# The constant of the one-hot comparisons moves from SBUF to PSUM in a graph layer

**Profiler page.** One profiled execution on the slowest core, in us unless ns is written; L12 is line 12 of the kernel. 1 busy time (PEld: TensorE's weight loads), 2 busy tenths in 40 slices (PEclk: granted clock), 3 DMA queues, 4 the chain that ended last, 5 costly groups with the idle time before them and its releaser, 6 DMA issues. The chain is left out here.

```text
span 1442.4 us, 10213 instructions
## 1 busy us (share of the span) xinstructions
PE 436.4 (30%) x1903; PEld 269.3 (19%) x1903; DVE 798.8 (55%) x1639; ACT 156.2 (11%) x450; POOL 885.6 (61%) x841
## 2 busy tenths in 40 slices
PE   4998756521111212121211112121211111120296
PEld 2554433310010101010100101010101001010175
DVE  6913999855454545545454545455454545455465
ACT  1222222100000000000000000000000000000056
POOL 0000000177777777777777777777777777777574
PEclk9999555555555555555555555555555555555599
DMA  3222110256566565656565665656565655655556
GB/s 89 71 71 72 36 36 18 75 180 206 186 200 200 195 205 188 203 191 205 184 203 183 206 199 189 208 194 200 194 204 183 204 196 190 202 191 195 169 159 190
DMA packets 79707, 240.50 MB, mean 167 GB/s; under 512 B 17822, under 2 KB 24971, under 8 KB 79691
## 3 DMA queue, kind: packets, MB, share of 16 engines
q0 software_dynamic: 39984, 109.24, 26.4%
q1 hardware_dynamic: 39706, 131.09, 25.2%
HBM read 124.30 MB, written 115.95 MB: 167 GB/s over the span
## 5 line engine op out<-in xcount | busy, mean ns | idle before, releaser
L364 POOL DMA_INDIRECT ring<-h_rows,nbr_now x782 | 835.1, 1068 | 500.0 <-ACT nbr_now L606 262.1
L893 DVE SCALAR_TENSOR_TENSOR runmax<-runmax,same_now,ring 128x256 f32<-128x256 f32 x782 | 381.0, 487 | 523.0 <-DMA ring<-h_rows,nbr_now 501.6
L512 PE MATMUL tp<-hot_i,hot_p 128*128 128x50 bf16 x782 | 40.9, 218 | 820.0 <-DVE hot_i L870 820.0
L512 PEld LDWEIGHTS tp<-hot_i,hot_p 128*128 128x128 bf16 x782 | 34.8, 119 | 852.2 <-DVE hot_i L870 852.2
L868 DVE TENSOR_TENSOR hot_p<-iota,node_p 128x2176 bf16<-128x2176 bf16 x46 | 111.4, 2422 | 4.9 <-issue 4.3
L492 PE MATMUL mm_ps<-w_cat,xt 128*125 128x256 f32 x200 | 103.5, 671 | 23.0 <-ACT xt L417 23.0
L697 DVE TENSOR_TENSOR ring<-ring 128x256 f32<-128x256 f32 (+5 forms) x238 | 105.1, 442 | 3.5
L698 DVE TENSOR_TENSOR ring<-ring 128x256 f32<-128x256 f32 (+5 forms) x238 | 104.5, 439 | 0.0
L406 PE MATMUL mm_ps<-w_cat,xt 128*125 128x256 f32 x200 | 93.9, 620 | 0.6
L417 ACT COPY xt<-xt_ps 128x250 f32<-128x250 f32 x150 | 55.3, 369 | 349.6 <-PE xt_ps L388 300.3
L606 ACT COPY nbr_now<-nbr 128x17 int32 (+1 forms) x46 | 9.4, 207 | 643.2 <-DVE runmax L893 643.2
(11 more groups left out here) (109 smaller groups left out, 364.0 us busy)
## 6 DMA issues: line engine op xcount, KB each, us to landing
running_max<-runmax SPq DMA_DIRECT2D x92, 640.0 KB
running_max<-runmax SPq DMA_DIRECT2D x46, 512.0 KB
running_max<-runmax SPq DMA_DIRECT2D x46, 384.0 KB, 3.1
ring<-h_rows,nbr_now POOLq DMA_INDIRECT x782, 2.9
x_again<-in_x SPq DMA_DIRECT2D x50, 125.0 KB
runmax<-in_x SPq DMA_DIRECT2D x10, 560.0 KB
h_rows<-runmax SPq DMA_DIRECT2D x10, 560.0 KB
out_y<-base SPq DMA_DIRECT2D x10, 560.0 KB
```

Source lines behind the costliest of these rows:

```text
L364: pool.indirect_dma_start(ring[:, h * HR + r, :], None, h_dram, bass.IndirectOffsetOnAxis(ap=nbr_now[:, h, r:r + 1], axis=0)).then_inc(s_r ...
L512: ins = pe.matmul(cnt_ps, hot_p[:, h, r, :], hot_i[:, h, r, :], start=False, stop=False, skip_group_check=True)
L893: dve.scalar_tensor_tensor(out=runmax[:, slot, :], in0=runmax[:, slot - 1 if slot else 2 * HR - 1, :], scalar=same_now[:, h, r:r + 1], in1 ...
```

**Starting point.**

- time, median of 3 runs (lowest, highest): 1447.07 us (1446.24, 1447.42)
- the profiled execution, first to last instruction: 1442.4 us
- GpSimd busy: 885.6 us (61%), 841 instructions
- VectorE busy: 798.8 us (55%), 1639 instructions
- TensorE busy with matmuls: 436.4 us (30%), 1903 instructions
- ScalarE busy: 156.2 us (11%), 450 instructions
- DMA busy share, 300 to 700 us: 0.60, at 197 GB/s

**Task.**

```python
neighbors_repr = relu(x[dst] @ fc_w + fc_b)
aggregated = maximum(segment_max(neighbors_repr, src, 6250), 0.0)
y = x + concatenate([x, aggregated], axis=1) @ weights_matrix
out = layernorm(y)
```

**Change tried.** The row of numbers is no longer copied by GpSimd into a bf16 buffer in SBUF. ScalarE copies it from the loaded constants to a free part of a PSUM bank, as f32, and both comparisons read it there. `node_p`, `node_i` and the outputs stay bf16 in SBUF.

```diff
-        iota = sb("iota", [P, P], BF16)
...
+        iota_ps = bp[:, D:D + P]
...
+        s_iota = sem("iota_in_psum")
...
-            pool.tensor_copy(iota[:, :], cst[:, C_IOTA:C_IOTA + P])
             pool.memset(eps[:, :], EPS).then_inc(s_wcat, 1)
...
+            act.wait_ge(s_consts, 16)
+            act.copy(iota_ps, cst[:, C_IOTA:C_IOTA + P]).then_inc(s_iota, 1)
             for s in range(2):
                 h_evacuate(act, group_tiles(s, s))
...
-            dve.wait_ge(s_wcat, 1)
+            dve.wait_ge(s_iota, 1)
...
-                dve.tensor_tensor(hot_p[:, h, :, :], iota[:, :].unsqueeze(1).to_broadcast([P, HR, P]),
+                dve.tensor_tensor(hot_p[:, h, :, :], iota_ps.unsqueeze(1).to_broadcast([P, HR, P]),
                                   node_p[:, bass.ds(t0, HR)].unsqueeze(2).to_broadcast([P, HR, P]), ALU.is_equal)
-                dve.tensor_tensor(hot_i[:, h, :, :], iota[:, 0:NT].unsqueeze(1).to_broadcast([P, HR, NT]),
+                dve.tensor_tensor(hot_i[:, h, :, :], iota_ps[:, 0:NT].unsqueeze(1).to_broadcast([P, HR, NT]),
                                   node_i[:, bass.ds(t0, HR)].unsqueeze(2).to_broadcast([P, HR, NT]),
```

**After the run.** New time over old: 0.9447, so faster.

The changed kernel takes 1364.72 us (median; 1362.6 to 1367.47) against 1446.65 us before: 82 us less by these medians. The ratio of the runs is 0.9447, 95% interval [0.9424, 0.947]; that is 80 us, 77 to 83.

What follows compares the result with a forecast made beforehand. GpSimd's 782 gathers, issued one after the other, were taken to bound the kernel from about 281 to 1354 us. Of 46 x 1.89 = 87 us of holds, 82 were counted as gain, giving 1365 us, range 1352 to 1392 us.

Steps and rivals of the forecast that it cites:

- GpSimd's pace bounds the stage: From about 281 to 1354 us, 782 gathers issued one after the other bound the kernel; GpSimd's 1.25 us pace stays.
- two operands in SBUF are what holds it: At hot_p, two SBUF inputs hold GpSimd's gather until the comparison ends; leaving one frees it, 87 us if the hold goes.
- The size: Over the 46 half bodies, 46 x 1.89 = 87 us of holds, of which 82 us were taken as gain.
- differences of phase: The held gather's phase differs from half to half, one reason to take 82 of the 87 us.
- other stretched gather: Another gather in the cited rows, 1.14 us long, said to have another cause than the hold beside hot_p.
- forecast way to end slower: hot_p's length or output holds GpSimd; PSUM operand adds 0.1 us per comparison, 46 x 0.1 us, about 1452 us; slower 0.04.

**Why the prediction was right.**

**The main cause, stated outright.** The gathers of 128 rows that GpSimd issues one after the other set the pace of the longest stage, and 46 times in it VectorE ran a comparison that read two operands from SBUF for 2.42 us. Each held one gather that began inside it: that gather did not go on until the comparison was over and ended 0.82 us after it, with 2.0 to 3.2 us instead of 0.95. With one operand in PSUM the comparison takes as long as before (2421 against 2422 ns), and all 92 gathers that begin in it take 0.95 us. The gathers' busy time fell from 835.1 to 755.2 us, 79.9 of the 82 us gained.

**That GpSimd's pace bounds the stage, right.** Between two gathers GpSimd paused for 0.30 us and no more, 237.9 us in all both before and after, so what the gathers gained reached the end: the last one starts 82.0 us earlier, and VectorE's wait for gathered rows fell by 82.2 us (501.6 to 419.4). DMA, at a busy share of 0.65 instead of 0.60, did not become the limit.

**That two operands in SBUF are what holds it, right, and now shown.** The rows before the change could not tell this from the operand's type. With the row as f32 but in SBUF the kernel took 1445.97 us beside 1445.95 before: the type is not it. With the first operand left in SBUF and the second one of the long comparison in PSUM it took 1382.01 us, as with only the first operand of that comparison moved (1382.86 us): which operand leaves does not matter. Nor does it seem to be the operand in PSUM as such that frees the gather: in the tail of the kernel before, nine gathers begin inside a `bn_stats`, which has one operand in SBUF and none in PSUM, and take 0.94 to 0.95 us.

The Trainium skill, SBUF — State Buffer, section "Who interferes with whom", says that a VectorE instruction with two SBUF inputs contends with a GpSimd instruction that reads SBUF, and one with at most one SBUF input, outside the 2-port modes, does not. These runs agree with both halves, for this comparison; the prediction had left out the condition on the modes. The same section infers that descriptor generation, needing the write interface, escapes `tensor_tensor`. Here a gather, which takes its row numbers from a tile in SBUF, is held at its start, but the last 0.82 us of all 46 held gathers ran beside the short comparison, which was also a `tensor_tensor` with two operands in SBUF, and took no longer for it. That does not contradict the inference; which step of a gather is held no run here shows.

**The size, right, and to the microsecond by luck.** The forecast was 82 us, and 82 is the difference of the medians; by the ratio it is 80 us, with 77 to 83 us as the interval. The sum was 46 times a hold of 1.89 us, read off one gather, which makes 87, less 5 us for differences of phase that were not worked out. The 46 held gathers of the trace before lost 78.1 us, 1.70 us each. It is less than 1.89 since the gather's place within the comparison differs from half to half: one begun 0.06 us into it took 3.18 us, one begun 1.17 us into it 2.08 us. The other gathers lost 1.8 us less than before, which makes the 79.9. The 2 us beyond these are not of this cause: the first gather started 2.2 us earlier, and in the kernel with the short comparison alone moved, whose time did not change, it also started 1.7 us earlier than in the one before. The prediction's other stretched gather, of 1.14 us, which it put down to another cause, ended 0.82 us after an instruction of the running maximum, so it looks like the same hold by another instruction; the change leaves it alone, and the sum lost nothing by it.

**The short comparison was passed over, and that proved harmless.** The sum counted only the long one. With the short one alone moved to PSUM the kernel took 1446.28 us, ratio 0.9996 [0.9987, 1.0006]: before the change it cost nothing, since a gather released by the long comparison is still at work when the short one (1.03 us) runs, and the next begins too late to be held: none of the 782 begins inside it. With the long one alone moved, the short one takes over the holding, and the gathers take 17.2 us more than with both moved. So both had to move for the full gain.

**The forecast way to end slower did not come.** It was that the comparison's length or its output holds the gather; both are unchanged in the kernel after, and the hold is gone.

**What stays open.** After the change 755.2 - 782 x 0.946 = 15 us of stretch remain, nearly all in 102 gathers of 1.0 to 1.27 us. Of these 100, with 14.5 of the 15 us, end 0.81 to 0.83 us after an instruction of the running maximum, which also reads two tiles in SBUF but for only 0.49 us at a time. That is the mark of the same hold; no run moved one of its operands to show it. Before the first half a `tensor_scalar` with one operand in SBUF left the same mark (a gather of 0.99 us that ended 0.81 us after it), so the count of operands is shown as the cause for the comparison and not as a rule for every instruction.

**What to carry to other kernels.**

Where GpSimd issues indirect DMAs and is the limit, look for gathers that last longer than their median and see which VectorE instruction ends a fixed time before them; a long one with two operands in SBUF is the suspect, even if VectorE has time to spare. Put one of its operands in PSUM (a constant is the easiest), and do so for every such instruction in a row, or the next one takes over the holding. If PSUM has no room, cut the long instruction: in four pieces, with all operands in SBUF, it was worth 50 us here, where the change was worth 82.

**What the runs showed of the hardware that was not expected.**

- Parts of a change need not add up: the long comparison alone gained 63 us, the short one alone 0, both 82.
- The hold lasts for one instruction, not for a run of them: between two VectorE instructions with no gap in the trace the gather is let in, and then ends 0.82 us later, whichever comparison held it.
- Only the start of a gather is held. The 40 gathers of the trace before that were already running when a long comparison began took at most 1.2 us, and the last 0.82 us of a held one ran unstretched beside the short comparison, which has two operands in SBUF as well.
- Each hold lines GpSimd up with VectorE, so that with the long comparison in four parts the later holds were short (0.08 and 0.17 us) in 37 of 46 halves, not half an instruction long.
- An f32 operand broadcast from PSUM cost the comparison nothing: 2421 ns against 2422 with bf16 in SBUF.
